# Gathers without an index check, grouped turns in attention, and three buffers for relation rows

**Profiler page.** How to read it: one execution, slowest core, us unless ns; L and a number is a source line. 1 busy time by engine, 2 the same in 40 slices (tenths; PEclk the granted TensorE clock), 3 DMA queues, 4 the chain that set the end, 5 groups by cost and what they waited for, 6 DMA issues and landing times. The chain is left out here.

```text
span 4114.2 us, 68060 instructions
## 1 busy us (share of the span) xinstructions
PE 2946.4 (72%) x19190; PEld 2492.5 (61%) x19190; DVE 2397.7 (58%) x8709; ACT 1893.5 (46%) x4552; POOL 2795.9 (68%) x2656
## 2 busy tenths in 40 slices
PE   4600277776777477666665889879887888689997
PEld 1100166665666466666665777767776777477776
DVE  6766488887999634444443223323234777577877
ACT  5857333333555345444444233323233766444444
POOL 5545577756777577777775777677776777575550
PEclk9855599998999788887787999999998999899999
DMA  2279544446888545555554445445455988677774
GB/s 64 66 235 309 174 150 146 153 146 197 277 277 277 166 132 158 156 154 155 158 151 137 139 156 161 159 129 157 155 164 179 287 275 285 193 207 218 214 212 150
DMA packets 444493, 748.78 MB, mean 182 GB/s; under 512 B 74999, under 2 KB 118574, under 8 KB 444146
## 3 DMA queue, kind: packets, MB, share of 16 engines
q1 hardware_dynamic: 302658, 510.60, 38.2%
q0 software_dynamic: 86448, 131.28, 13.5%
q10 hardware_dynamic: 55040, 102.78, 6.6%
HBM read 498.86 MB, written 296.87 MB: 193 GB/s over the span
## 5 line engine op out<-in xcount | busy, mean ns | idle before, releaser
L1992 POOL DMA_INDIRECT t_in_a<-table_b,idx_w x882 | 966.1, 1095 | 368.2 <-issue 360.9
L1992 POOL DMA_INDIRECT t_in_a<-table_a,idx_w x882 | 950.3, 1077 | 306.0 <-issue 273.8
L2017 PE MATMUL wide<-t_in_c,t_in_a 128*128 128x172 f32 x2940 | 559.7, 329 | 323.9 <-DMA t_in_a<-table_b,idx_w 258.5
L2125 ACT ACTIVATE feat<-wide 128x512 f32<-128x512 f32 x490 | 290.6, 593 | 1024.4 <-PE wide L2017 1022.9
L2017 PEld LDWEIGHTS wide<-t_in_c,t_in_a 128*128 128x128 f32 x2940 | 457.5, 199 | 364.1 <-DMA t_in_a<-table_b,idx_w 292.6
L2092 PEld LDWEIGHTS wide<-weights,feat 128*128 128x128 f32 x3920 | 524.2, 199 | 158.5 <-issue 151.9
L2283 DVE TENSOR_TENSOR t_node_y<-wide,bias 128x512 f32<-128x512 f32 x294 | 201.0, 684 | 681.2 <-PE wide L2092 678.5
L2161 ACT ACTIVATE t_node_h<-t_node_y,scale 128x128 f32<-128x128 f32 x1176 | 468.4, 485 | 191.0 <-DVE scale L2334 189.5
L2092 PE MATMUL wide<-weights,feat 128*128 128x128 f32 x3920 | 537.5, 282 | 6.3 <-DVE t_node_y L2289 3.6
L2513 POOL DMA_INDIRECT t_in_a<-table_a,idx_w x294 | 297.1, 1011 | 203.7 <-issue 112.5
L2302 DVE TENSOR_TENSOR t_node_y<-t_node_y,t_in_x 128x1024 f32<-128x1024 f32 x98 | 120.1, 1226 | 482.8 <-ACT t_node_y L2141 480.6
(11 more groups left out here) (325 smaller groups left out, 5592.9 us busy)
## 6 DMA issues: line engine op xcount, KB each, us to landing
t_in_b<-table_a SPq DMA_DIRECT2D x196, 512.0 KB
t_in_b<-table_b SPq DMA_DIRECT2D x147, 512.0 KB
xs<-t_node_y SPq DMA_DIRECT2D x147, 512.0 KB
t_in_x<-xs SPq DMA_DIRECT2D x147, 512.0 KB, 7.4
table_b<-t_node_h ACTq DMA_DIRECT2D x98, 512.0 KB, 4.0
table_a<-t_node_h ACTq DMA_DIRECT2D x98, 512.0 KB, 7.9
t_in_x<-in_x SPq DMA_DIRECT2D x194, 256.0 KB, 6.3
table_a<-t_node_h SPq DMA_DIRECT2D x49, 512.0 KB, 5.9
```

What stands on the lines that cost most here:

```text
L1992: pool.indirect_dma_start(out=got_rows[:, n % DS, h * WIN + j, :], out_offset=None, in_=st.table, in_offset=bass.IndirectOffsetOnAxis(ap=i ...
L2017: last = nc.tensor.matmul(by_g[:, :, p0:p0 + WP], got_rows[:, k, h * WIN + j, :], window[:, n % MR, h * WIN + j, :].rearrange("p (g q) -> ...
L2125: nc.scalar.activation(flat_half(q), sum_bank(q)[:, :], ACT.Copy).then_inc(flat.of(q), 1)
```

**Starting point.**

| what | value |
|---|---|
| median of 3 runs | 4115.51 us (4111.75 to 4125.8) |
| the profiled execution | 4115.9 us, span 4114.2 us |
| PE / DVE / ACT / POOL busy | 72% / 58% / 46% / 68% |
| gathers of the six stages by list of targets (L1992) | 1764, mean 1.095 and 1.077 us |
| gathers of the mean's second list (L1986) | 294, mean 1.133 to 1.158 us |
| attention's gathers (L2513) | 294, mean 1.011 us |
| PE idle ahead of the mean's sums (L2044), released by gathers of table_a | 267.6 us |
| DMA queue q0 (software) | 86448 packets, 131.28 MB, 13.5% of 16 engines |
| DMA share, 2340 to 2930 us / 2930 to 3500 us / 1100 to 1180 us | 0.49 / 0.72 / 0.89 |
| POOL and PE busy, 2340 to 2930 us | 444.13 and 511.12 of 590 us |
| POOL and PE busy, 3600 to 4114 us (attention) | 262.53 and 454.56 of 514 us |

**Task.**

```python
edge_index = jnp.stack([src, dst])                    # 25,000 edges, sorted by dst
h = relu(layernorm(x)); x = x + L0(h)                 # two graph convolutions: segment_sum((h@W)[src] * norm, dst)
h = relu(layernorm(x)); x = x + L1(h)                 # mean over both directions: h[src] to dst, h[dst] to src
h = relu(layernorm(x)); x = x + L2(h)                 # three isomorphism layers: segment_sum(h[src], dst), then an MLP
h = relu(layernorm(x)); x = x + L3(h)                 # attention with relation rows
# L3:
triple = concatenate([h[src], h[dst], relation_embedding[edge_type]], axis=1)
c = triple @ W1 + b1
b = leaky_relu(c @ w2)
alpha = softmax of b over the edges of one dst
out = leaky_relu(segment_sum(c * alpha[:, None], dst))
```

**Patch.** Four things are changed. The gathers of the six stages and of attention lose the index check (`bounds_check`). Their empty places, which had an index beyond the table, get a valid one: the list of targets keeps the source that stands there, the mean's second list takes the number of its own partition. Attention's four transposes of a half come first and its four products after them. The relation rows go through three buffers instead of two, a group is stored only when four gathers of the next group are issued, and fifteen groups instead of eleven are made beside the sorting.

```diff
-        REL_GROUPS, REL_EARLY = TILES // HS, 11
+        REL_GROUPS, REL_EARLY = TILES // HS, 15
...
-                     for t in (row_ids, same)]
-            got_, put_ = added[0], added[1]
+                     for t in (row_ids, same, msg)]
+            got_, put_ = added[0:3], added[3:6]
+
+            def keep(n):
+                pool.wait_ge(got_[n % 3].sem, got_[n % 3].base + 16 * HS * (n // 3 + 1))
+                pool.dma_start(rel_edges[n * HS * P:(n + 1) * HS * P, :].rearrange("(k p) f -> p k f", k=HS), rings[n % 3])\
+                    .then_inc(put_[n % 3].sem, 16)
             for n in range(lo, hi):
-                ring = rings[n % 2]
-                if n >= 2:
-                    pool.wait_ge(put_.sem, put_.base + 16 * (n - 1))
+                if n >= 3:
+                    pool.wait_ge(put_[n % 3].sem, put_[n % 3].base + 16 * (n // 3))
                     own_instruction(pool)
                 for k in range(HS):
...
+                    if k == HS // 2 and n > lo:
+                        keep(n - 1)
+            keep(hi - 1)
...
                         link(v.tensor_tensor(w_[1], w_[0], until[:, :, :].to_broadcast([P, WIN, LIST]), ALU.is_lt))
...
-                        link(v.tensor_scalar(w_[2], w_[1], -FAR, FAR, ALU.mult, ALU.add))
...
-                        v.tensor_tensor(w_[3], w_[2], listed[:, :, :, S_], ALU.add)
+                        v.tensor_copy(w_[3], listed[:, :, :, S_])
...
                                     pool.indirect_dma_start(out=back_rows[n % DS][:, h * WIN + j, :], out_offset=None,
-                                                            in_=st.table, bounds_check=NP - 1, oob_is_err=False,
+                                                            in_=st.table,
                                                             in_offset=bass.IndirectOffsetOnAxis(ap=idx_s[:, w:w + 1], axis=0))\
...
                                 pool.indirect_dma_start(out=got_rows[:, n % DS, h * WIN + j, :], out_offset=None, in_=st.table,
-                                                        in_offset=bass.IndirectOffsetOnAxis(ap=idx_w[:, w:w + 1], axis=0),
-                                                        bounds_check=NP - 1, oob_is_err=False).then_inc(got.of(q), 16)
+                                                        in_offset=bass.IndirectOffsetOnAxis(ap=idx_w[:, w:w + 1], axis=0))\
+                                    .then_inc(got.of(q), 16)
...
-                        chain.link(dve, v.tensor_scalar(empty, at_, 0.0, FAR, ALU.is_equal, ALU.mult))
+                        chain.link(dve, v.tensor_scalar(empty, at_, 0.0, part[:, 0:1], ALU.is_equal, ALU.mult))
...
                         for g in range(HG):
-                            to = banks[5][:, g * P:g * P + P]
-                            nc.tensor.matmul(to, turned_sum[r % 2][:, g * P:g * P + P], ident[:, :], start=g == 0, stop=False,
-                                             is_transpose=True, skip_group_check=True)
-                            last = nc.tensor.matmul(to, turned_own[n % KEEP][:, h * HALF + g * P:h * HALF + g * P + P],
+                            nc.tensor.matmul(banks[5][:, g * P:g * P + P], turned_sum[r % 2][:, g * P:g * P + P], ident[:, :],
+                                             start=g == 0, stop=False, is_transpose=True, skip_group_check=True)
+                        for g in range(HG):
+                            last = nc.tensor.matmul(banks[5][:, g * P:g * P + P], turned_own[n % KEEP][:, h * HALF + g * P:h * HALF + g * P + P],
                                                     weights[:, W_RD, :], start=False, stop=g == HG - 1, skip_group_check=True)
                         last.then_inc(out_made.of(r), 1)
```

More of the change, by code:

```diff
@@ L272, in relation_rows @@
                     t = n * HS + k
-                    pool.indirect_dma_start(out=ring[:, k, :], out_offset=None, in_=rel_table,
+                    pool.indirect_dma_start(out=rings[n % 3][:, k, :], out_offset=None, in_=rel_table,
                                             in_offset=bass.IndirectOffsetOnAxis(ap=type_idx[:, t:t + 1], axis=0))\
[L275 to L278, removed]
+                        .then_inc(got_[n % 3].sem, 16)
+                    if k == HS // 2 and n > lo:
+                        keep(n - 1)
+            keep(hi - 1)
             if hi == REL_GROUPS:
-                pool.dma_start(rel_edges[TILES * P:(TILES + 1) * P, :], ring[:, 0, :]).then_inc(put_.sem, 16)
-                pool.wait_ge(put_.sem, put_.base + 16 * (REL_GROUPS + 1))
+                pool.dma_start(rel_edges[TILES * P:(TILES + 1) * P, :], rings[0][:, 0, :]).then_inc(added[6].sem, 16)
+                pool.wait_ge(added[6].sem, added[6].base + 16)
+                for k in range(3):
+                    pool.wait_ge(put_[k].sem, put_[k].base + 16 * len(range(k, REL_GROUPS, 3)))
         def own_instruction(eng):
@@ L548, in _ @@
                 pool.wait_ge(inverse_in.sem, 1)
-                pool.dma_start(rel_table.rearrange("(c p) f -> p c f", c=2), rel_x).then_inc(added[2].sem, 16)
-                pool.wait_ge(added[2].sem, added[2].base + 16)
+                pool.dma_start(rel_table.rearrange("(c p) f -> p c f", c=2), rel_x).then_inc(added[7].sem, 16)
+                pool.wait_ge(added[7].sem, added[7].base + 16)
                 relation_rows(pool, 0, REL_EARLY)
@@ L870, in _ @@
                         link(v.tensor_tensor(over[:, 0:1], over[:, 0:1], over[:, 1:2], ALU.add))
-                        v.tensor_copy(node_i_[:, :, :], w_[0])
-                        link(v.tensor_scalar(w_[2], w_[1], -FAR, FAR, ALU.mult, ALU.add))
+                        link(v.tensor_copy(node_i_[:, :, :], w_[0]))
                         v.tensor_scalar(part_i[:, :, :], node_i_[:, :, :], 2, None, ALU.arith_shift_right)
                         link(v.tensor_scalar(turn_i[:, :, :], node_i_[:, :, :], HG - 1, None, ALU.bitwise_and))
-                        v.tensor_tensor(w_[3], w_[2], listed[:, :, :, S_], ALU.add)
+                        v.tensor_copy(w_[3], listed[:, :, :, S_])
                         link(v.scalar_tensor_tensor(out=w_[4], in0=turn_i[:, :, :], scalar=float(WP), in1=part_i[:, :, :],
@@ L887, in _ @@
                         link(v.tensor_copy(late_i[:, :], late[:, 0, 1:2]))
-        for s, n in ((root_in, TILES), (scale_in, 1), (inverse_in, 1), (added[2], 16)):
+        for s, n in ((root_in, TILES), (scale_in, 1), (inverse_in, 1), (added[7], 16)):
             s.base += n
@@ L2514, in _ @@
                                                     in_offset=bass.IndirectOffsetOnAxis(
-                                                        ap=idx_w[:, q * WIN + j:q * WIN + j + 1], axis=0),
-                                                    bounds_check=NP - 1, oob_is_err=False).then_inc(got.of(q), 16)
+                                                        ap=idx_w[:, q * WIN + j:q * WIN + j + 1], axis=0))\
+                                .then_inc(got.of(q), 16)
                 @block.tensor
@@ L2785, in gnn_kernel @@
         run_stages(None, start, lambda eng: relation_rows(eng, REL_EARLY, REL_GROUPS))
-        added[0].base += 16 * TILES
-        added[1].base += 16 * (REL_GROUPS + 1)
+        for k in range(3):
+            added[k].base += 16 * HS * len(range(k, REL_GROUPS, 3))
+            added[3 + k].base += 16 * len(range(k, REL_GROUPS, 3))
+        added[6].base += 16
         before, chained = [s.base for s in signals], chain.base
```

**Outcome.** Run time went down by 2.5%.

The changed kernel takes 4016.88 us (median of 4 runs, 4011.61 to 4023.98) against 4120.23 us of the kernel before in the same runs: a ratio of 0.9747, 95% interval [0.9722, 0.9773], some 103 us less. The profiled execution took 4011.61 us, its span is 4009.5 us.

A forecast was written before the change was run, and what follows sets the result against it. It took POOL's relation stores to end the first layer norm's block and POOL's nearly unbroken gathers to keep TensorE waiting in the six stages. 4115 less 25, less 70, plus 15 gave 4035 us, range 3955 to 4090 us.

The forecast's parts named there:

- 15 us for traffic: Six stages' gathers: empty places now move 512 bytes each, some 50 MB more on q0; may cost 15 us.
- 10 us for the start: Sorting's block: fifteen early groups run to about 201 us, past the next block's start at 195 us; some 10 us lost.
- the 70 us for the gathers: Six stages: dropping the check saves 0.05 to 0.06 us a gather, at most some 110 us; perhaps 70 reach the end.
- a share guessed from TensorE's busy time: Isomorphism layers: TensorE busy 511 of 590 us, so perhaps 70 of some 110 us saved on gathers reach the end.
- The strongest way to the other side: Stages with busy DMA: added rows land late, TensorE waits 10% of some 1,000 us longer; time 4135 us.
- The start: First layer norm's block: late groups leave the path, gaining about 35 us; early groups lose some 10; net 25 us.
- price of a group: Relation rows with three buffers: seven gathers and a store at about 1.25 us each, some 10.1 us a group.
- 35 us of gain: First layer norm's block: thirteen late groups leave the path and the layer norm sets the end, about 35 us gained.
- Attention's order: Attention: transpose and product's two passes take three steps of 0.11 us, no gap at the switch; order worth nothing.

**Why the prediction was right.**

The prediction was 4035 us, range 3955 to 4090 us, and the kernel took 4016.9 us. The direction, the two causes and their order of size held. Luck had a part in how close it came: 15 us for traffic and 10 us for the start were charged and not found, and the 70 us for the gathers came from a share that does not describe what happened. The terms were these.

**The gathers without a check: forecast 70 us less, measured 75 to 80 us less. This is the main cause.** With the check put back alone, empty places left valid, the kernel took 4092.0 us against 4016.9 us; by their differences to the kernel before, run beside each, it is 80 us. A gather's median issue is 0.997 us with the check and 0.944 us without. The forecast put 0.05 to 0.06 us down to the check, though the means of the two kinds of gathers differed by 0.145 us, because attention's gathers, which have the check too, took 1.011 us on average. That reading was right: the rest of the difference is a tail of longer gathers, up to 2 us, which stayed when the check went. The tail costs more than the check did: in the mean stage POOL is still busy for 617.0 us, where 588 gathers of 0.944 us would be 555 us. No run shows what makes it. The Trainium skill, page "Perfetto Trace Analysis", section "DMA Instruction — SWDGE (GPSIMD)", says that the end of such an instruction in the profile is when the last processor has written its descriptors, not when the data have moved. The trace agrees: the 78 gathers of the mean's second list into one of its four buffers land 3.5 us after issue (median) and are shown as 0.944 us long. It was the shown time that the change made shorter; those landings, 2.6 us before, did not get shorter.

**Where it reached the end.** The forecast let 70 of 110 us reach the end, by a share guessed from TensorE's busy time, 511 of 590 us. No such share acts; it is all or nearly nothing by stage, and the 1,470 gathers of the mean and the isomorphism stages, at 53 ns, are 78 us. Where POOL issues without a break and TensorE waits for rows, all of it reaches the end: in the mean stage POOL's busy time differs by 38.7 us and the stage by 39.4 us between the kernels with and without the check (the stage by 30 to 35 us for three more kernels without it). Elsewhere hardly any does. The first convolution went from 456.6 to 459.6 us: POOL's wait for TensorE there grew from 11.8 to 41.9 us. The second went from 451.5 to 448.7 us only, with VectorE busy for 417.33 of 448.7 us. Attention, where POOL waits for TensorE too, kept its 556 to 557 us.

**The added rows: forecast 15 us more, not found.** They are there: POOL's DMA queue moved 182.61 MB instead of 131.28. But with the valid indices and the check still there, the stages from the first convolution on took 3636.8 us against 3631.0 us before, and kernels with equal gathers differ there by up to 17 us. A likely reason, argued and not tested, is that POOL issues up to four blocks ahead without waiting for a landing, so that rows which land later do not slow its pace. The strongest way to the other side, TensorE waiting 10% longer for rows in the busy stages, did not happen, not even in the last isomorphism stage, where the DMA share rose from 0.79 to 0.85 and the stage fell from 445.3 to 429.4 us.

**The start: forecast 25 us less (35 gained, 10 lost), measured 30 us less (30 gained, nothing lost).** With the relation rows made as before and everything else changed, the first gather started at 483.7 us instead of 453.3 us, and the kernel took 4051.1 us, 34 us more. The gain is POOL's tail: before, POOL stored its last rows at 470 us, 29 us after the layer norm itself had ended; afterwards it is done at 373 us. The forecast's price of a group held: it put 10.1 us, and with three buffers and eleven early groups the other seventeen took 176 us, 10.4 us each. Its 35 us of gain were counted from the end of VectorE, idle from 436 us on, but ScalarE worked until 441 us, so 30 us came of it. The loss of 10 us is the step that failed. The sorting's block did get 7.9 us longer, but the layer norm behind it got 8 us shorter, and with eleven early groups and three buffers the first gather started at 452.9 us, with fifteen at 453.3 us. That four groups' 3.8 MB had left the layer norm, whose DMA engines were 0.93 busy, is the likely reason and not shown: the kernel before moved 2.8 MB less in that block than the one with eleven early groups and three buffers (64.3 against 67.1 MB), and the block lasted as long. So the three buffers with the later store, which let POOL issue the next group while the last one lands, bring the whole gain, and the move of the groups is neutral.

**Attention's order: forecast nothing, measured nothing.** With turns and products alternating again the kernel took 4014.0 us, and a half's turns and products 1.33 us either way.

**What to carry to other kernels.**

Where an engine issues small gathers without a break and others wait for the rows, look at the cost of an issue before the bytes: here 53 ns of 1.30 us, 1,470 times in the stages that waited, were worth some 75 us, while 51 MB more cost nothing that could be measured. Guard the indices when they are built, and give empty places a valid one, if what multiplies the rows is zero anyway. And ask of each stage, one by one, what ends it: an issue made cheaper counts in full where POOL's issues set the pace and not at all where POOL waits for another engine. The same holds of work that is moved: here the stage that received it became 8 us longer, the stage that lost it became 8 us shorter, and nothing was won.

**What the runs showed of the hardware that was not expected.**

The check's price does not depend on whether any index is out of range: a gather takes 0.997 us (median) with a third of the places empty, and 0.997 us with none, against 0.944 us without the check. Empty places did save traffic, 131.28 against 182.61 MB, but no issue time.

The packets of q0, the queue of POOL's gathers, are 86,448 with skipped places and without, though its bytes rose by 39%.
